# GpSimd's merge pieces three slots later, and a filler counted in columns

## The diff under test

For merges k = 8 to 15 GpSimd's two pieces move from r = 2 and 4 to r = 5 and 7, VectorE's row sum from 4 to 7, and VectorE's final scaling from 8 to 10. The wanted columns of a slot fall from 2750 to 2640, and the filler, which rounded up to whole products of 256 columns, now ends in a product of the columns that are lacking (at least 32). With the same `beside(t)` a slot held 2816 or 2824 columns before and holds 2640 after, in products of 256 and one shorter.

```diff
-BESIDE, RAISE, HEADS_END = 2750, 4500, 300
+BESIDE, RAISE, HEADS_END = 2640, 4500, 300
...
             def merged(k, r):                     # GpSimd, k >= 2 * B
...
-                if r == 2:
+                if r == 5:
                     hold(pool, "t_rd", 2 * k + 2)
                     ch.link(g.tensor_tensor(num("rd2", H), F("rd"), F("rd"), ALU.mult))
                     hold(pool, "m_ss", k + 1)
...
-                if r == 4:
+                if r == 7:
                     hold(pool, "m_now", k + 1)
                     ch.link(g.tensor_scalar(one("nown"), one("now"), 1.0 / (HEAD * HEAD), None, ALU.mult))
                     clip(ch, one("sow"), one("nown"), 1, one("cam"), one("cbm"))
...
             def keep_busy(t):
 
                 wanted = RAISE if t < 4 or t % 64 in (0, 1) and t < HEADS_END else BESIDE
-                count = -((beside(t) - wanted) // D)
-                if count > 0:
+                lacking = wanted - beside(t)
+                if lacking > 0:
                     pe.wait_ge(s["l_gF"], t + 1)
-                for i in range(count):
-                    mm(pF[:, D:2 * D], ident16[:], zeros[:], start=False, stop=False, skip_group_check=True)
+                while lacking > 0:
+                    n = min(D, max(lacking, 32))
+                    mm(pF[:, D:D + n], ident16[:], zeros[:, 0:n], start=False, stop=False, skip_group_check=True)
+                    lacking -= n
...
             def merged(k, r):                     # VectorE
...
-                if r == 4:
+                if r == (4 if k < 2 * B else 7):
                     v.wait_ge(s["m_mn"], k + 1)
                     d.tensor_reduce(one("now"), num("smn", H), axis=AX.X, op=ALU.add).then_inc(s["m_now"], 1)
                 if k < 2 * B:
                     merged_ahead(k, r)
-                if r == 8:
+                if r == (8 if k < 2 * B else 10):
                     v.wait_ge(s["m_F"], k + 1)
```

## The computation

```python
D, H, FF = (256, 16, 1024); HD = D // H            # x is (4, 512, 256)
...
scores = jnp.einsum('bhqd,bhkd->bhqk', qt, kt) / math.sqrt(HD)
attn = jax.nn.softmax(scores, axis=-1)
out_h = expmap0(jnp.einsum('bhqk,bhkd->bhqd', attn, vt))
attn_out = plin(_from_heads(out_h), w_o, b_o)       # _from_heads: logmap0 per head, rescale, expmap0 per row
attn_t = g_msa * logmap0(attn_out)
x = mobius_add(residual, expmap0(attn_t))
...
ff = plin(plin(xm, w_f1, b_f1), w_f2, b_f2)
...
def step(carry, xw_t):                              # 512 steps, one after the other
    a = xw_t + prev_h @ Wh
    i, f, o = (jax.nn.sigmoid(a[:, j * 256:(j + 1) * 256]) for j in range(3))
    g = jnp.tanh(a[:, 3 * 256:])
    next_c = f * prev_c + i * g
    next_h = o * jnp.tanh(next_c)
```

## Baseline

| | before |
|---|---|
| median of 3 runs, us | 1699.41 |
| profiled execution, us / its span | 1704.82 / 1703.1 |
| TensorE products busy (share of the span) | 1504.9 us (88%) |
| of these L784 (LSTM) / L822 (filler, x3316) | 515.9 / 451.5 us |
| VectorE / ScalarE / GpSimd busy | 69% / 54% / 27% |
| granted TensorE clock, 600 to 1300 us, by 100 us | 0.98 0.95 0.96 0.88 0.95 0.98 0.97 |
| granted TensorE clock, 1300 to 1700 us | 1.00 |
| LSTM steps | first filler at 416 us, last at 1696 us |

### Its profile

The page is one execution under the profiler, slowest core; times in us unless marked ns, Lnnn a source line. Parts: engine busy times, 40 slices in busy tenths (PEclk is TensorE's granted clock), DMA queues, the critical chain, the costliest instruction groups (busy, mean ns, idle before and its releaser), DMA issues.

```text
span 1703.1 us, 65744 instructions
## 1 busy us (share of the span) xinstructions
PE 1504.9 (88%) x25387; PEld 1261.3 (74%) x25387; DVE 1182.9 (69%) x6690; ACT 915.1 (54%) x3335; POOL 466.2 (27%) x1246
## 2 busy tenths in 40 slices
PE   3565658548999999999999999999999999999998
PEld 3444546437887888888888888888788888888887
DVE  6465657636888787868786868677766767676665
ACT  0334349627676666565656565657454454544433
POOL 4222220200515142515151515151513314140100
PEclk9767675567999999989998989899999999999999
DMA  8000000000000000000000000000000000000000
GB/s 247 0 0 0 0 0 2 1 1 5 3 3 10 3 10 3 9 3 9 8 5 7 5 9 3 9 3 9 3 9 3 9 3 9 6 3 6 3 6 6
DMA packets 16711, 18.39 MB, mean 11 GB/s; under 512 B 6037, under 2 KB 15385, under 8 KB 16409
## 3 DMA queue, kind: packets, MB, share of 16 engines
q1 hardware_dynamic: 13016, 10.51, 2.1%
q10 hardware_dynamic: 3392, 3.81, 0.8%
HBM read 12.21 MB, written 2.10 MB: 8 GB/s over the span
## 4 chain that ended last, share of the span: by engine, by line
PE 64%; DVE 10%; POOL 4%; ACT 4%; issue 4%; POOLq 0%; ACTq 0%; DVEq 0%
PE psum L784 22%; PE psum L822 19%; PE psum L760 4%; PE psum L725 4%; PE psum L732 3%; PE psum L660 3%; DVE weights L1146 2%; POOL sc L262 2%; PE psum L672 2%; PE psum L740 2%; PE psum L774 2%; ACT weights L895 1%; DVE gA L1386 1%; DVE gF L1388 1%; POOL sc L464 1%
## 5 line engine op out<-in xcount | busy, mean ns | idle before, releaser
L784 PEld LDWEIGHTS psum<-hl,wh 128*128 128x128 f16 x16384 | 480.3, 96 | 86.0 <-DVE hl L1404 74.6
L784 PE MATMUL psum<-hl,wh 128*128 128x8 f16 x16384 | 515.9, 172 | 5.8 <-DVE hl L1404 3.7
L822 PE MATMUL psum<-zeros,ident 128*128 128x256 f16 x3316 | 451.5, 276 | 7.4 <-DVE gF L1388 2.1
L822 PEld LDWEIGHTS psum<-zeros,ident 128*128 128x128 f16 x3316 | 304.8, 98 | 79.4 <-DVE gF L1388 17.9
L992 ACT ACTIVATE tA<-gA 128x16 f32<-128x16 f32 x512 | 110.4, 216 | 434.1 <-DVE gA L1386 433.6
L1146 DVE TENSOR_TENSOR weights<-w,weights 128x256 f16<-128x256 f32 x512 | 202.9, 418 | 18.7 <-ACT weights L895 18.4
L1386 DVE TENSOR_REDUCE gA<-psum 128x16 f32<-128x32 f32 x512 | 96.5, 189 | 148.3 <-PE psum L784 141.6
L901 ACT ACTIVATE w<-psum 128x512 f32<-128x512 f32 x256 | 154.4, 603 | 4.9 <-DVE weights L1146 4.5
L1402 DVE TENSOR_TENSOR hl<-ot 128x8 f16<-128x8 f32 x512 | 90.1, 176 | 95.1 <-ACT ot L998 94.9
L895 ACT ACTIVATE weights<-psum 128x512 f16<-128x512 f32 x256 | 153.6, 600 | 3.9 <-PE psum L672 3.9
L998 ACT ACTIVATE ot<-cnew 128x8 f32<-128x8 f32 x512 | 109.6, 214 | 81.6 <-DVE cnew L1395 31.9
(11 more groups left out here) (301 smaller groups left out, 2318.2 us busy)
## 6 DMA issues: line engine op xcount, KB each, us to landing
arena<-in_x_dram SPq DMA_DIRECT2D x4, 512.0 KB, 9.6
wf<-in_L_cond_w_f_dram SPq DMA_DIRECT2D x2, 1024.0 KB, 17.2
xr<-in_x_dram SPq DMA_DIRECT2D x64, 32.0 KB, 1.8
out_dram<-place SPq DMA_DIRECT2D x64, 32.0 KB, 1.6
qTs<-in_L_cond_w_ada_dram ACTq DMA_DIRECT2D x1, 1536.0 KB
oT<-in_L_cond_Wh_dram ACTq DMA_DIRECT2D x1, 1024.0 KB, 14.1
wx<-in_L_cond_Wx_dram SPq DMA_DIRECT2D x1, 1024.0 KB, 18.8
rows<-in_L_cond_b_ada_dram ACTq DMA_DIRECT2D x4, 128.0 KB, 14.4
```

The lines of the kernel that those rows point to most:

```text
L784: last = mm(cols, wh16[:, half, kc, (g0 + c) * P:(g0 + c + 1) * P], hl[:, :, kc, :, 2].rearrange("p e b -> p b e"), start=False, stop=c == ...
L822: mm(pF[:, D:2 * D], ident16[:], zeros[:], start=False, stop=False, skip_group_check=True)
```

## A guess before measuring

Bound in most slots by the LSTM's chain and TensorE's products together, once in each late merge by GpSimd's late clip. 1699.4 - 22 (stalls) - 14 (half clock) - 5 (filler) = 1658 us; predicted 1660 us, range 1643 to 1690.

## Measured

Run time went down by 1.6%.

| us | before | after |
|---|---|---|
| median of 16 runs | 1705.44 (1697.03 to 1708.23) | 1684.29 (1663.30 to 1694.73) |
| profiled execution / its span | 1704.82 / 1703.1 | 1693.78 / 1692.0 |
| TensorE products busy | 1504.9 | 1504.7 |
| L784 / filler (L822, now L823) | 515.9 / 451.5 | 516.7 / 425.8 |

The ratio is 0.9837 (95% interval 0.9815 to 0.9859); the two medians give 1684.29 / 1705.44 = 0.988. The ratio leaves out the seven of the sixteen executions that lie between 1693 and 1695 us, over 1.5% above the kernel's fastest, but they will turn out to be the kernel's own doing, and the profiled execution is one of them. The changed file has two more lines in the filler, so L954 here is L952 of before, and L1406 is L1404.

The account below looks back on a forecast made before the run.

Parts of the forecast that it names:

- The late merges: Eight late merges: GpSimd's pieces ahead of the clip of post r = 23; stalls (22 us) and half clock after (14 us) vanish.
- The filler's own price at full clock: Filler losing 176 to 184 columns a slot: only slots where L784 doesn't wait for hl gain, 5 us over the run.
- the strongest way to the other side: Ordinary slots: lower column count drops the clock, 0.66 us more in a fifth of 512 steps, 68 us; slower chance 0.08.

## Afterwards

### Why the prediction was right about the merges and wrong about the filler

The forecast was 1660 us, 39 us less than the 1699.41 us from which it started; measured were 1684.29 against 1705.44 us, 21 us less. The direction held and the largest term was right, but one step failed, and the time was missed by 24 us. That the range (1643 to 1690 us) still held it is due to its width: no term of the sum led there.

**The late merges: right, mechanism and size.** The forecast said that GpSimd's merge stood ahead of the clip of post r = 23, that ScalarE, in order, kept the LSTM's tanh waiting behind it, that each of eight stalls cost 2.8 us (22 us), that the clock fell to 1.2 GHz behind each (14 us), and that both would vanish: 36 us. With the moved pieces alone and the old filler the kernel took 1667.64 us beside 1704.65: 37 us. Slot by slot, in the profiled executions, the eight groups of sixteen slots with a stall fell by 39.7 us and the other slots by nothing (the loop began 3.1 us later, which brings the whole difference near to 37). Of the 37 us, 22 are the stalls and the other 15 are put down to the clock, by subtraction. VectorE's 22.0 us of waiting for tanh are gone, and L954 starts with no idle time before it. The forecast told GpSimd's lateness as work; part of it was a wait of its own, for VectorE's sum of the squares (L1212) in the merge's first piece, up to 2.2 us each time:

```profile
POOL sc L480 <- DVE sc L1212: 15.1, 7, 2.2
```

Moving the piece back takes this wait out of the clip's way too. The forecast also held that the merge would find room: its last GpSimd product ends at 843.9 us, before the step of its reader's slot begins at 844.7. This part is the main cause of the measured gain.

**The filler's own price at full clock: right, a little small.** The forecast gave 5 us. The changed kernel with the old column count in slots 4 to 63 took 1659.92 us, 7.7 us less than with the old filler everywhere. The gain sits in slots 64 to 319 (0.3 to 0.5 us in nearly every sixteen slots); from slot 320 on the changed kernel gains 0.6 us in 192 slots. There TensorE's weight loads wait for hl in 147 of some 163 slots (1310 to 1690 us), so fewer columns shorten little.

**The clock under the smaller filler: the failed step.** The sum took the lost columns for pure gain and left the clock out; it named the lower clock only as the strongest way to the other side, at 68 us, with a chance of 0.08 for a slower kernel. It came, in fewer slots and at a higher price for each: in slots 10 to 44 a slot took 3.69 us in place of 2.75, 0.9 us more, where the forecast had 0.66. In the profiled execution of the changed kernel the clock falls in slot 10 and is back only after slot 44, 130 us later:

```profile
446.00:575.00 129.00, 129.00 (x1839) 104.69 (x1838) 87.24 (x481) 75.87 (x255) 35.98 (x93) 0.50 0.02 4
```

Slots 0 to 63 take 205.6 us there, against 172.9 before: 32.8 us lost. That the filler's count in slots 4 to 63 causes it was shown three ways: with 2816 columns in the same new form the time is 1666.39 us and the clock full; with the old count in slots 4 to 63 alone it is 1659.92 us; with the old count in slots 4 to 19 alone it is 1664.30 us, and the profiled execution keeps the full clock up to slot 43. By medians the low clock costs 1684.29 - 1659.92 = 24 us. The balance: 37 us for the merges and 8 for the filler at full clock, less 24 for the lost clock, is the 21 us measured.

**Why these slots.** This stays open. Up to slot 44 a head's score products stand in every slot, from 46 on in every second, and in all three profiled executions that had lost the clock there it came back in slot 45 or 46 (at 575 us; at 558 us, for the second time, in the kernel with the new filler alone, whose merges were left where they had been; at 545 us with the old count in slots 4 to 19). That too low a filler hurts where heads stand in every slot would fit this, but no run varied the heads, and a stretch of 3.4 us at 1.2 GHz in slots 55 and 56 (at 599 us; at 581 us with the filler alone) does not fit. Nor is a small filler by itself the trigger. In the changed kernel the fall came right behind slot 9, whose filler had shrunk to one product of 72 columns. With the filler alone the clock stayed full over the same slots 9 and 10 and fell behind slot 22, whose filler is nine products; with the old count in slots 4 to 19 it stayed full over eight slots with the 72 columns (25 to 30, 32 and 33) and fell behind slot 42. The changed kernel and that with the filler alone hold the same work up to slot 83, so between them the place of the first fall differs by execution, not by kernel. Nor did the trace of before show how near to the edge it stood: its clock was 1.00 in the very slots in which the changed kernel lost it.

**Why one kernel gave 1663 and 1695 us.** The kernel with the merges moved and the old filler spread over 1.7 us in four executions, the changed kernel with the old count in slots 4 to 63 over 1.6 us. The changed kernel spread over 31 us in sixteen, seven of them between 1693 and 1695 us, and the mean granted clock of each goes with its time (0.879 at 1693.78 us, 0.894 at 1679.71, 0.910 at 1663.30). The profiled execution is one of the seven and loses 32.8 us in slots 0 to 63. Where the others lost the clock was not profiled; that those with a higher mean clock lost it for a shorter time follows from these clocks only.

**The two halves are not additive.** With the filler changed and the merges left, the kernel took 1744.66 us, 40 us more than before, though with the merges moved the same filler costs 17 (1684.29 against 1667.64). VectorE's waits for tanh were the same 22.0 us; behind the stalls the low clock lasted longer, 119 us in all at half speed against 65.

The clock has two levels in all these rows, 1.00 and 0.50, with means between them only where a stretch holds both. The Trainium skill, "TensorE: Matmul & The Clock Gate", section "What's actually happening", says the same: the granted rate follows how busy TensorE has been recently and is either half or full. The rows agree on the two levels. That section's table gives the lower level to an idle engine. Here the profile, whose matmul ends are modelled, has TensorE's products 9.93 us busy in the ten microseconds in which the clock falls, and 129.00 of 129 while it stays low, against 9.21 us at full clock in the same ten microseconds of the kernel before; so the measurement decides: the profile's busy share doesn't tell whether the clock holds.

### What to carry to other kernels

Find the in-order queue in which a short, urgent piece stands behind a long one that has slack: moving the long one back by a few slots was worth 37 us with no instruction saved, of which the granted clock behind each stall was about two fifths. Work that exists to hold the clock has an edge that a trace at full clock doesn't show; cut it stage by stage, keep the old amount in the stage that loses the clock, and take a spread of 31 us among runs of one kernel, where its close variants have 2, as a sign that a stage stands on that edge. When two changes act on one clock, measure each alone: here the one costs 17 or 40 us, depending on the other.

### What the runs showed of the hardware

- TensorE can sit at 1.2 GHz for 129 us with its products busy in all of it by the profile; what a low clock costs this kernel is 32.8 us for 133 us at half clock, a quarter of the time, since a slot from 10 to 44 takes 3.69 us in place of 2.75 and not twice as long.
- A filler of 2640 in place of 2816 to 2824 columns a slot lost the clock in slots 10 to 44 of the profiled execution, and by the mean clocks in all sixteen executions for some time (0.878 to 0.910, against 0.916 and 0.917 with the old count in slots 4 to 63). Where it falls differs: behind slot 9, 22 or 42 in the profiled executions of three kernels with that filler. It also left the clock low for 119 us behind eight unchanged stalls, in place of 65.
- GpSimd's power of 16 elements per partition (128x16) took 2.98 us, that of one element (128x1) 0.57 us. The large one is the longest single piece of the merge that held up the clip behind it.
